# Four transformer layers on eight cores: weight loads cut into pieces of 512 words, and a wait for four causal masks instead of eight

## The chip, the cores and the metric

The kernel runs on the eight cores of one Trainium2 chip. Each core has TensorE (matrix products), VectorE, ScalarE, GpSimd and SyncE (here it only issues DMAs), and 16 DMA engines that move data between HBM and the on-chip memory. All cores run the same program on different sequences and don't wait for each other. The metric is the device time of the slowest core in microseconds.

## The reference, cut to what matters

There are 64 sequences of 128 rows and 256 features, and for each a context of the same shape. Four layers follow one another:

```python
# layer 0: causal self-attention, cross-attention to ctx, MLP, three layernorms
z  = mha(x, x, Wq1, Wk1, Wv1, causal=True);  x1 = layernorm(x + z)
z  = mha(x1, ctx, Wq2, Wk2, Wv2);            x2 = layernorm(x1 + z)
x  = layernorm(x2 + relu(x2 @ fc1.T + b) @ fc2.T + b)
# layer 1: rmsnorm, rotary attention with 16 heads of 64 (4 for keys), gated MLP with 1024 columns
# layer 2: layernorm, attention with 16 heads of 16, output product, residual
# layer 3: scores multiplied by a mask, clipped at 50, softmax, output product, layernorm
```

In layer 0's first attention a score counts only where the key's column is not behind the query's row (`cols[None, :] > cols[:, None]` is set to minus infinity). Each core loads all weights once.

## The kernel before

**Tiling and stages.** A core has 8 sequences (`B`), four of them in flight (`G`). A sequence passes five attentions, numbered 0 to 4 (`a`), with the products and norms in between. The steps of the four engines are listed in `ORDERS`, one string for each engine, as `name.a.u.b` (`b` is the sequence); each engine walks its list. Semaphores hold the engines together: `ready(w)` makes TensorE wait for the load that holds weight `w`, `once` leaves a wait out if a higher one has been made on the same engine.

**Weights.** All weights stand side by side in one tensor `w_sb` of 128 partitions. `WEIGHTS` gives their widths in words per partition, `LOADS` groups neighbours into ten loads, each with one semaphore `w_<load>`:

```python
LOADS = [("q0", "q0", "q0"), ("k0", "k0", "k0"), ("v0", "v0", "v0"), ("second", "qk1", "fc2"), ("third", "q2", "kv2"),
         ("o2", "o2", "o2"), ("gate", "gate", "up"), ("down", "down", "down"), ("fourth", "qk3", "o3"),
         ("last", "qk4", "o4")]
```

Their widths are 512, 512, 512, 2560, 3072, 2048, 4096, 2048, 2048 and 2048 words (2 KB to 16 KB in a partition). SyncE's program issues them through `fetch`, the first four at the start, and each later one when TensorE has finished a certain `keys` step (`keys_made`), so that the loads are spread over the first 80 us. Between them it issues the inputs of the first four sequences, constants and rows of norms (`rows_sb`, in three parts: early, middle, late).

**Masks.** GpSimd makes eight masks at the start, in a loop over `before_key` (four blocks) and then `after_query` (four blocks), each with an increment of semaphore `causal`. TensorE adds them to the scores of attention 0 with matmuls against an identity. `by_query` (step `nat`) makes the scores by query and uses `before_key`; `flip`, later, makes them transposed and uses `after_query`. Both call `causal_blocks`. Between the two, VectorE takes the maxima of the first scores (L1180, `words`).

**Names in the profile.** L620, L648 and L634 are the three groups of matmuls of a `nat` step (penalty, masks, scores), L673, L648 and L656 those of a `flip` step, L684 `lift`, L692 `shift`, L539 all products with weights, L531 transposes, L1006 the masks on GpSimd, L1149 a layernorm's first operation on VectorE, L1332 the weight loads.

Of the kernel before, what the change touches and what calls it, by code (L numbers as in the profile page):

```python
# [35 lines left out]
R = 4  # L36
# [27 lines left out]
def offsets(items):  # L64

    at, out = 0, {}
    for name, width in items:
        out[name] = (at, width)
        at += width
    return out, at  # L70


W_OFF, W_ALL = offsets(WEIGHTS)
# [216 lines left out]
LOADS = [("q0", "q0", "q0"), ("k0", "k0", "k0"), ("v0", "v0", "v0"), ("second", "qk1", "fc2"), ("third", "q2", "kv2"),  # L290
         ("o2", "o2", "o2"), ("gate", "gate", "up"), ("down", "down", "down"), ("fourth", "qk3", "o3"),
         ("last", "qk4", "o4")]


def load_of(w):

    return next(n for n, first, last in LOADS if W_OFF[first][0] <= W_OFF[w][0] <= W_OFF[last][0])
# [48 lines left out]
def build(nc, x_d, ctx_d, xT_d, ctxT_d, mask1_d, mask3_d, w_d, rows_d, cols_d, consts_d, out_d):  # L346
# [3 lines left out]
    with es:  # L350
        def sb(name, shape, dt=fp32):
            return es.enter_context(nc.sbuf_tensor(name, shape, dt))
# [3 lines left out]
        w_sb = sb("w_sb", [P, W_ALL])  # L356
# [43 lines left out]
        before_key = sb("before_key", [P, R, P], bf16)  # L400
# [31 lines left out]
        def sem(name):  # L432
            if name not in names:
                names[name] = es.enter_context(nc.semaphore(name))
            return names[name]
# [31 lines left out]
        def once(eng, semaphore, value):  # L467

            if passed.get((id(eng), id(semaphore)), 0) < value:
                eng.wait_ge(semaphore, value)  # L470
                passed[id(eng), id(semaphore)] = value
# [40 lines left out]
        def tensor_program(pe):  # L512
            def ready(w):

                once(pe, sem(f"w_{load_of(w)}"), 16)

            def begin(name, b):

# [47 lines left out]
            def queries(a, b):  # L566
                inputs_ready(a, b)
                w = f"qk{a}" if a else "q0"
                ready(w)
                src = actT[:, b % G, 0:2, :] if a else actT[:, b % G, 2:4, :]  # L570
                end(transposed(begin(f"m{a}", b), w, 0, src), f"m{a}", b)

            def keys(a, b):
                g = b % G
                if a == 4:
                    once(pe, *loaded("ctxT", b))
                else:
                    inputs_ready(a, b)
                w, first = (f"qk{a}", D) if a else ("k0", 0)
                ready(w)  # L580
                src = ctxT[:, g, :, :] if a == 4 else actT[:, g, 2:4, :]
                ps = begin(f"sv{a}", b)
                transposed(ps, w, first, src)
                ready(f"v{a}")
                end(product(ps[:, D:2 * D], lambda c: src[:, c, :], lambda c: W(f"v{a}")[:, c, :], C),
                    f"sv{a}", b)
# [9 lines left out]
            def rows_of(r):  # L596
                return slice(32 * r, 32 * r + 32)
# [41 lines left out]
            def causal_blocks(mask):  # L639

                once(pe, sem("picked"), 1)
                once(pe, sem("causal"), 2 * R)
                for r in range(R):
                    cols = slice(32 * r, 32 * r + 32)
                    for u in range(U):
                        out = scores_ps[:, u, :].rearrange("p (k s) -> p k s", k=HU)[:, :, cols]
                        same = ident_b[rows_of(u), rows_of(u)].unsqueeze(1).to_broadcast([32, HU, 32])
                        nc.tensor.matmul(out, mask[rows_of(u), r, :], same, start=False, stop=False,  # L648
                                         skip_group_check=True)
# [18 lines left out]
            def flip(a, b):  # L668

                once(pe, sem("scored"), U * (TURN_OF[a, b] + 1))  # L670
                if a < 2:
                    for u in range(U):
                        nc.tensor.matmul(scores_ps[:, u, :], pen[rows_of(u), b % G, :],  # L673
                                         pick[rows_of(u), :, :].rearrange("p k s -> p (k s)"), start=True, stop=False,
                                         skip_group_check=True)
                if a == 0:
                    causal_blocks(after_query)
                transposed_scores(a, b, False).then_inc(sem("flipped"), 1)
# [648 lines left out]
        with nc.Block() as block:  # L1327
            @block.sync
            def _(sp):
                def fetch(name, first, last):  # L1330
                    at, end = W_OFF[first][0], sum(W_OFF[last])
                    sp.dma_start(w_sb[:, at:end], w_d[:, at:end]).then_inc(sem(f"w_{name}"), 16)  # L1332

                def keys_made(a, b):

# [2 lines left out]

                sp.dma_start(actT[:, 0, 2:4, :], xT_d[0]).then_inc(sem("xT_zero"), 16)
                fetch(*LOADS[0])  # L1340
                sp.dma_start(consts[:, 0:SMALL], consts_d[:, 0:SMALL]).then_inc(sem("su_small"), 16)
                fetch(*LOADS[1])
                fetch(*LOADS[2])
                sp.dma_start(consts[:, SMALL:ROPE], consts_d[:, SMALL:ROPE]).then_inc(sem("su_cols"), 16)
# [174 lines left out]
```

## Time and profile before

| | us |
|---|---|
| three timed runs | 516.72 (median), 513.57, 517.91 |
| the profiled execution, its own time | 518.26 |
| its span on the slowest core, core 7 | 516.4 |
| its spans on the eight cores | 509.6 to 516.4 |

The profile is taken by the hardware on one execution, for every core. A span runs from a core's first to its last instruction. A timeline lists instructions in order of time, neighbours of one kind merged, and in square brackets how long the engine had been idle before and what ended that; "issue" means that no semaphore did. "PE" is TensorE, "DVE" VectorE, "ACT" ScalarE, "POOL" GpSimd, "SP" SyncE. The granted clock is given as a share of the full 2.4 GHz.

### The profile page before, as it was taken

How to read it: one execution, taken by the hardware profiler on the slowest of the kernel's cores; microseconds unless marked ns; L12 is line 12 of the kernel's file. 1: busy time of each engine (PE TensorE's matmuls, PEld its weight loads, DVE VectorE, ACT ScalarE, POOL GpSimd, SP SyncE). 2: the span in 40 equal slices, each digit the busy share in tenths (PEclk: the TensorE clock that was granted, in tenths of full speed). 3: DMA queues.
4: the chain of work that ended last, by engine and by line, in shares of the span. 5: the costliest groups of instructions: out<-in, count | busy, mean ns of one | idle time of the engine just before them, and what ended most of it. 6: DMA issues, size and time to landing. Idle time of an engine off the chain costs nothing.

```text
span 516.4 us, 15306 instructions; the slowest of 8 cores (509.6 to 516.4 us)
## 1 busy us (share of the span) xinstructions
PE 492.5 (95%) x6294; PEld 418.1 (81%) x6294; DVE 308.3 (60%) x1035; ACT 298.0 (58%) x882; POOL 186.3 (36%) x362
## 2 busy tenths in 40 slices
PE   8799698999999999999999999999999999999993
PEld 5678586899798899888887887797989889798872
DVE  0577758896533334545688888876854263443476
ACT  2445255477785524567856755576577348537792
POOL 4212212578933301001512442556654524101072
PEclk9999889999999999999999999999999999999998
DMA  7465535000000100010000000000000000000001
GB/s 191 149 162 148 165 126 204 1 1 13 18 11 1 48 11 11 12 32 22 27 13 23 18 2 13 1 4 1 1 3 2 1 3 0 1 2 3 1 1 42
DMA packets 10309, 19.22 MB, mean 37 GB/s; under 512 B 1024, under 2 KB 8448, under 8 KB 9344
## 3 DMA queue, kind: packets, MB, share of 16 engines
q1 hardware_dynamic: 10240, 18.25, 11.8%
q8 instruction: 50, 0.82, 0.7%
q14 instruction: 19, 0.16, 0.1%
HBM read 17.20 MB, written 1.05 MB: 35 GB/s over the span
## 4 chain that ended last, share of the span: by engine, by line
PE 78%; DVE 12%; issue 3%; ACT 3%; POOL 2%; DMA 1%; SPq 0%; POOLq 0%; DVEq 0%
PE gen_ps L539 46%; PE gen_ps L531 9%; PE scores_ps L656 5%; PE scores_ps L634 5%; PE gen_ps L710 4%; DVE words L1180 4%; PE gen_ps L722 3%; PE scores_ps L630 3%; ACT probT L854 2%; PE scores_ps L692 1%; DMA consts<-consts_dram 1%; PE scores_ps L620 1%; POOL rstd L980 1%; DVE xs L1152 1%; PE scores_ps L648 1%
## 5 line engine op out<-in xcount | busy, mean ns | idle before, releaser
L539 PE MATMUL gen_ps<-actT,w_sb 128*128 128x128 f32 x1344 | 170.3, 279 | 4.9 <-issue 3.1
L539 PEld LDWEIGHTS gen_ps<-actT,w_sb 128*128 128x128 f32 x1344 | 161.3, 194 | 10.3 <-issue 5.7
L980 POOL TENSOR_TENSOR rstd<-ve,consts 128x1 f32<-128x1 f32 x56 | 32.5, 583 | 146.2 <-DVE ve L1142 113.7
L1180 DVE TENSOR_REDUCE words<-scores_ps 128x4 f32<-128x512 f32 x96 | 60.6, 682 | 39.5 <-PE scores_ps L634 39.4
L854 ACT ACTIVATE probT<-scores_ps 128x512 f32<-128x512 f32 x96 | 51.2, 606 | 40.1 <-PE scores_ps L692 40.1
L539 PE MATMUL gen_ps<-w_sb,actT 128*128 128x256 f32 x224 | 59.5, 389 | 1.0 <-ACT actT L917 0.7
L539 PE MATMUL gen_ps<-w_sb,wide 128*128 128x256 f32 x256 | 57.8, 381 | 0.0
L1067 POOL TENSOR_SCALAR prob<-prob,rden 128x128 f32<-128x128 f32 x128 | 45.8, 378 | 27.0 <-DVE rden L1240 27.0
L539 PEld LDWEIGHTS gen_ps<-w_sb,wide 128*128 128x128 f32 x256 | 47.6, 190 | 6.5 <-ACT wide L830 0.3
L861 ACT ACTIVATE prob<-prob,negmax 128x128 f32<-128x128 f32 x128 | 49.6, 395 | 5.5 <-DVE negmax L1170 5.5
L830 ACT ACTIVATE wide<-gen_ps 128x512 f32<-128x512 f32 x48 | 28.4, 598 | 29.9 <-PE gen_ps L710 20.9
L539 PEld LDWEIGHTS gen_ps<-w_sb,actT 128*128 128x128 f32 x224 | 38.9, 193 | 5.7 <-ACT actT L917 1.0
L1026 POOL TENSOR_SCALAR probT<-probT 128x512 f32<-128x512 f32 x32 | 19.6, 627 | 49.3 <-DVE probT L1177 49.3
L656 PE MATMUL scores_ps<-wide,plainT 32*128 32x256 f32 x512 | 35.3, 390 | 0.3 <-ACT wide L879 0.3
L1170 DVE CUSTOM_DVE_ANT_0 prob<-scores_ps,mask 128x128 f32<-128x128 f32 x128 | 28.6, 283 | 10.0 <-PE scores_ps L630 9.0
L710 PE MATMUL gen_ps<-probT,v 128*32 128x128 f32 x1024 | 34.2, 275 | 0.2 <-ACT probT L857 0.2
L710 PEld LDWEIGHTS gen_ps<-probT,v 128*32 128x32 f32 x1024 | 26.1, 109 | 5.7 <-issue 3.0
L634 PE MATMUL scores_ps<-plainT,wide 32*128 32x128 f32 x768 | 27.3, 279 | 0.0
L656 PEld LDWEIGHTS scores_ps<-wide,plainT 32*128 32x128 f32 x512 | 23.4, 184 | 4.5 <-issue 2.2
L879 ACT ACTIVATE wide<-gen_ps,head_bias,consts 128x128 f32<-128x128 f32 x64 | 24.1, 464 | 4.1 <-PE gen_ps L539 4.0
L634 PEld LDWEIGHTS scores_ps<-plainT,wide 32*128 32x128 f32 x768 | 23.6, 187 | 3.1 <-issue 2.8
L1053 POOL TENSOR_TENSOR wide<-wide 128x256 f32<-128x256 f32 x32 | 23.1, 745 | 6.5 <-DVE wide L1214 6.5
(125 smaller groups left out, 800.5 us busy)
## 6 DMA issues: line engine op xcount, KB each, us to landing
w_sb<-weights_dram SPq DMA_DIRECT2D x4, 1024.0 KB, 7.0
w_sb<-weights_dram SPq DMA_DIRECT2D x1, 2048.0 KB, 11.2
w_sb<-weights_dram SPq DMA_DIRECT2D x1, 1536.0 KB, 9.1
w_sb<-weights_dram SPq DMA_DIRECT2D x1, 1280.0 KB, 12.6
out_dram<-res SPq DMA_DIRECT2D x8, 128.0 KB, 1.7
w_sb<-weights_dram SPq DMA_DIRECT2D x3, 256.0 KB, 5.2
actT<-xT_dram SPq DMA_DIRECT2D x5, 128.0 KB, 2.6
rows_sb<-rows_dram SPq DMA_DIRECT2D x1, 640.0 KB, 6.9
```

Source lines behind the costliest of these rows:

```text
L531: last = nc.tensor.transpose(ps[:, k * P:(k + 1) * P], src, ident)
L539: last = nc.tensor.matmul(ps, lhsT(c), rhs(c), start=(c == 0), stop=(c == chunks - 1))
L634: last = nc.tensor.matmul(scores_ps[:, u, at], qT[rows, g, k // PAIR, k % PAIR, :], plainT[rows, g, k // PAIR, :], start=(a == 3), stop=Tr ...
L656: last = nc.tensor.matmul(scores_ps[:, u, c * PAIR * S:(c + 1) * PAIR * S], plainT[rows_of(u), g, c, :], qT[rows_of(u), g, c, :, :].rearra ...
L710: last = nc.tensor.matmul(ps[32 * k:32 * k + 32, u * S:(u + 1) * S], v16[:, b % G, HU * u + k, :], probT[:, slot, u, k, :], start=True, st ...
L830: release(nc.scalar.activation(dst, take(act, name, b)[:, 0:width], ACT.Copy), name, b)
L854: ins = nc.scalar.activation(probT[:, slot, u, :, :], scores_ps[:, u, :], ACT.Exp)
L861: ins = nc.scalar.activation(prob[:, u, k, :], prob[:, u, k, :], ACT.Exp, scale=-1.0, bias=negmax[:, u, k:k + 1], accum_out=den[:, u, k:k ...
L980: nc.gpsimd.tensor_tensor(dst, src, const("expo")[:, 0:width], ALU.pow)\
L1067: ins = nc.gpsimd.tensor_scalar(prob[:, u, k, :], prob[:, u, k, :], rden2[:, u, k:k + 1], 0.0, ALU.mult, ALU.add)
L1170: ins = nc.vector.tensor_tensor_reduce(out=prob[:, u, k, :], in0=ps[:, k, :], in1=mask1[:, g, :], scale=-1.0, scalar=3.4e38, op0=ALU.add, ...
L1180: ins = nc.vector.tensor_reduce(top[:, u, :], ps, AX.X, ALU.max, negate=True)
```

## The change

A load is now cut into pieces of at most 512 words, each a DMA of its own with 16 increments on the load's semaphore; TensorE waits until all pieces of the load have counted. And the first use of the causal masks waits for `R` = 4 increments, the second for all 8.

```diff
+PIECE = 512
+
+
+def pieces(first, last):
+
+    at, end = W_OFF[first][0], sum(W_OFF[last])
+    return [(x, min(x + PIECE, end)) for x in range(at, end, PIECE)]
+
+
+def landed(load):
+
+    name, first, last = next(l for l in LOADS if l[0] == load)
+    return 16 * len(pieces(first, last))
...
             def ready(w):
 
-                once(pe, sem(f"w_{load_of(w)}"), 16)
+                load = load_of(w)
+                once(pe, sem(f"w_{load}"), landed(load))
...
                 once(pe, sem("picked"), 1)
-                once(pe, sem("causal"), 2 * R)
+                once(pe, sem("causal"), R if mask is before_key else 2 * R)
...
                 def fetch(name, first, last):
-                    at, end = W_OFF[first][0], sum(W_OFF[last])
-                    sp.dma_start(w_sb[:, at:end], w_d[:, at:end]).then_inc(sem(f"w_{name}"), 16)
+                    for at, end in pieces(first, last):
+                        sp.dma_start(w_sb[:, at:end], w_d[:, at:end]).then_inc(sem(f"w_{name}"), 16)
```

SyncE's queue before, from the mask of attention 2 over the loads of o2, of gate and up, and of down:

```order
L1360 DMA mask<-mask_dram 128x4x128 [waits bank_full0]
L1332 DMA w_sb<-weights_dram 128x2048
L1332 DMA w_sb<-weights_dram 128x4096 [waits bank_full1]
L1332 DMA w_sb<-weights_dram 128x2048 [waits bank_full1]
L1367 DMA rows_sb<-rows_dram 128x1024
```

And the same place now:

```order
L1376 DMA mask<-mask_dram 128x4x128 [waits bank_full0]
L1348 DMA w_sb<-weights_dram 128x512 x4
L1348 DMA w_sb<-weights_dram 128x512 [waits bank_full1]
L1348 DMA w_sb<-weights_dram 128x512 x7
L1348 DMA w_sb<-weights_dram 128x512 [waits bank_full1]
L1348 DMA w_sb<-weights_dram 128x512 x3
L1383 DMA rows_sb<-rows_dram 128x1024
```

Only the first piece of a load waits for TensorE's progress; the others follow it. Line numbers are higher by 16.

TensorE's queue before, from the first scores of the first sequence to its flipped scores:

```order
L620 MATMUL scores_ps<-pen,pick 128x128 x15
L648 MATMUL scores_ps<-ident_b,before_key 128x4x32 [waits causal]
L648 MATMUL scores_ps<-ident_b,before_key 128x4x32 x15
L634 MATMUL scores_ps<-plainT,wide 128x128 x16
L539 MATMUL gen_ps<-actT,w_sb 128x128 x4
L673 MATMUL scores_ps<-pick,pen 128x512 [waits scored]
L673 MATMUL scores_ps<-pick,pen 128x512 x3
L648 MATMUL scores_ps<-ident_b,after_query 128x4x32 x16
```

And the same place now:

```order
L636 MATMUL scores_ps<-pen,pick 128x128 x15
L664 MATMUL scores_ps<-ident_b,before_key 128x4x32 [waits causal]
L664 MATMUL scores_ps<-ident_b,before_key 128x4x32 x15
L650 MATMUL scores_ps<-plainT,wide 128x128 x16
L555 MATMUL gen_ps<-actT,w_sb 128x128 x4
L689 MATMUL scores_ps<-pick,pen 128x512 [waits scored]
L689 MATMUL scores_ps<-pick,pen 128x512 x3
L664 MATMUL scores_ps<-ident_b,after_query 128x4x32 [waits causal]
L664 MATMUL scores_ps<-ident_b,after_query 128x4x32 x15
```

The order is the same; a second wait for `causal` stands before the `after_query` matmuls, and the first one asks for less.

## Rows read from the trace of the kernel before

**Rows 1.** Page, busy time of the engines: busy us (share of the span) xinstructions.
```profile
PE 492.5 (95%) x6294; PEld 418.1 (81%) x6294; DVE 308.3 (60%) x1035; ACT 298.0 (58%) x882; POOL 186.3 (36%) x362
```

**Rows 2.** Spans and mean granted clock of the cores.
```profile
core 0: 509.6 us, clock 0.995
core 1: 513.5 us, clock 0.992
...
core 6: 511.7 us, clock 0.995
core 7: 516.4 us, clock 0.989
```

**Rows 3.** Timeline of TensorE, core 7: start us, us, instruction, count [idle before].
```profile
14.58 0.41 PE L620 MATMUL scores_ps<-pen,pick 32*128 32x128 bf16 x16 [0.49 <-issue]
16.04 0.40 PE L648 MATMUL scores_ps<-ident_b,before_key 32*128 32x128 bf16 x16 [1.05 <-POOL after_query L1006]
...
39.45 1.11 PE L539 MATMUL gen_ps<-actT,w_sb 128*128 128x128 f32 x8
...
58.04 0.23 PE L684 MATMUL gen_ps<-ident_b,words 128*128 128x128 bf16 x1 [0.38 <-DVE words L1192]
61.41 1.87 PE L539 MATMUL gen_ps<-actT,w_sb 128*128 128x128 f32 x8 [3.14 <-issue]
...
67.47 0.55 PE L620 MATMUL scores_ps<-pen,pick 32*128 32x128 bf16 x16
```

**Rows 4.** Timeline of TensorE, core 0, the same steps.
```profile
57.28 0.23 PE L684 MATMUL gen_ps<-ident_b,words 128*128 128x128 bf16 x1 [0.38 <-DVE words L1192]
...
61.05 0.40 PE L620 MATMUL scores_ps<-pen,pick 32*128 32x128 bf16 x16 [0.31 <-ACT probT L854]
```

**Rows 5.** Windows, cores 7, 0, 6: busy time by engine, granted clock, DMA share, GB/s.
```profile
61.00:67.60 6.60, 6.19 (x44) 4.94 (x47) 1.45 (x6) 3.18 (x8) 0.94 (x3) 0.50 0.03 10
...
78.00:83.00 5.00, 4.29 (x92) 3.58 (x93) 3.97 (x12) 3.12 (x9) 1.74 (x3) 1.00 0.04 13
...
78.00:83.00 5.00, 3.99 (x54) 3.53 (x58) 2.94 (x8) 3.10 (x9) 1.44 (x3) 0.68 0.22 93
```

**Rows 6.** Timeline of TensorE, core 3, the last of sixteen matmuls.
```profile
52.47 0.28 PE L692 MATMUL scores_ps<-lifted,pick 32*128 32x128 bf16 x1 [2.88 <-issue]
```

**Rows 7.** Page, DMA queue (packets, MB, share) and issues (KB, us to landing).
```profile
q8 instruction: 50, 0.82, 0.7%
...
w_sb<-weights_dram SPq DMA_DIRECT2D x1, 2048.0 KB, 11.2
...
w_sb<-weights_dram SPq DMA_DIRECT2D x3, 256.0 KB, 5.2
...
rows_sb<-rows_dram SPq DMA_DIRECT2D x1, 256.0 KB, 12.2
```

**Rows 8.** DMA queues: core 7 in 54:59 and 59:60, core 3 in 50:51.
```profile
q1 hardware_dynamic: 81, 1.33, 93.7%
...
q8 instruction: 1, 0.02, 5.7%
...
q8 instruction: 1, 0.02, 5.6%
```

**Rows 9.** Weight loads' issues (ns min/median/max), and one row of SyncE's timeline, core 7.
```profile
L1332 SPq DMA_DIRECT2D w_sb<-weights_dram x10: 327/428/1010, 1.2 to 77.2; - x10
...
6.92 1.10 SPq L1351 DMA_DIRECT2D rows_sb<-rows_dram  x1
```

**Rows 10.** Timeline of VectorE, core 7, first reader of the early rows.
```profile
33.62 0.48 DVE L1149 SCALAR_TENSOR_TENSOR zn<-res,mv,rows_sb 128x256 f32<-128x256 f32 x1
```

**Rows 11.** Chain that ended last, core 7 from 10 to 25 us: start us, us, what.
```profile
12.02 0.72 POOL before_key L1006
...
15.27 0.72 POOL after_query L1006
...
17.46 2.50 DVE words L1180 x4
```

## Prediction

> **What bounds the kernel now.** I read the profile from the outside in. The page first: TensorE is busy 492.5 of 516.4 us [rows 1], so over the whole span there is little to win except the holes in TensorE's row and the stretches at the lower clock. Next the cores: the kernel's time is that of the slowest core, 516.4 us on core 7, while core 0 runs the same program in 509.6 us [rows 2]. Cores 2, 4 and 6 lie below 511.8, core 6 the highest of them, cores 1, 3, 5 and 7 between 513.5 (core 1) and 516.4. So up to 6.8 us of the time are not the program's work but something that strikes some cores. Then TensorE's timeline on core 7 beside core 0, to find where the lag arises, and the chain of waits for the start.
>
> Core 7 lies 0.76 us behind core 0 at 58.04 (core 0: 57.28), and 6.42 us behind at the next block of scores, 67.47 against 61.05 [rows 3, 4]. In between stands one hole: TensorE idle for 3.14 us before 61.41, put down to "issue", which means that it waited for no semaphore the profile shows [rows 3]. Behind the hole its granted clock is 0.50, the 1.2 GHz level, from 61.0 to 67.6 us [rows 5], so the hole costs 3.1 us and the low clock after it another 2.5 (6.42 - 0.76 - 3.14) to 3.3 (half of 6.6). Core 3 has the same kind of hole, 2.88 us before 52.47, in the middle of sixteen equal matmuls [rows 6], where no data dependence can begin.
>
> What ends the hole? The queue named "instruction" carries 50 packets, 0.82 MB, 16 KB each [rows 7]. TensorE executes 6294 matmuls and 6294 weight loads [rows 1], that is 12,588 / 50 = 252 per packet: this queue brings TensorE's program. On core 7 no such packet ran between 54 and 59 us, while the big load of gate and up filled the 16 DMA engines to 93.7%; one ran between 59 and 60, and TensorE resumed at 61.41 [rows 3, 8]. On core 3 the packet came between 50 and 51, at the end of the load before that one, and TensorE resumed at 52.47 [rows 6, 8]. My reading: a page of TensorE's instructions waits on one DMA engine behind the whole share that this engine has of a weight load. For the gate load a share is 2048 KB / 16 = 128 KB, in eight rows of 16 KB.
>
> **The change part by part.**
>
> *Pieces.* The first three loads are already 512 words wide and stay as they are; the other seven become 35 DMAs, so 28 are added. The words moved are the same, a wait counts all pieces of a load, so no matmul can start earlier on a part. What changes is the size of one DMA's share of an engine: for gate and up from 128 KB to 16 KB. If the engine turns to the instruction queue between DMAs, the wait falls from the drain of 128 KB (54 to 59 us, about 5 us) to an eighth, about 0.6 us, and the hole goes. If it does not turn there, the hole stays. I take the first, since the packets that were late came when a whole load ended and not at random. The lower bound of the gain is zero; below zero is the rival further down. The upper bound is the lag of core 7 behind the best core, 6.8 us.
>
> The Trainium skill, page "DMA: Bandwidth & Descriptors", section "Queues, rings and completion order", says that each engine goes round-robin between its queues and drains a whole packet, of about 9 to 17 descriptors, from one before it switches. Eight rows and a completion make nine, so by that rule the pieces do cut the wait to an eighth, and the sum is the one I take.
>
> Once the hole is gone, what is late next? Cores 2, 4 and 6 show it. They have no such hole, but a short low-clock stretch: core 6 has clock 0.68 over 78 to 83 us, where core 0 has 1.00 with the same program [rows 5], and it ends 2.1 us later [rows 2]. Nothing in the change touches the data that TensorE waits for there. So I set the odd cores at the level of the even ones with that stretch: the slowest core at 511.7 us instead of 516.4, a gain of 4.7 us.
>
> *The cost of more DMAs.* SyncE spends 0.33 to 1.01 us on the issue of a weight load, and 1.10 on the slowest row near them [rows 9]. Of what queues behind the added issues on SyncE, the first is rows_early and mask3, behind four added pieces of the second load: at most 4 x 1.10 = 4.4 us later. rows_early landed at 6.92 + 12.2 = 19.1 us [rows 7, 9], and its first reader is the layernorm at 33.62 [rows 10], so 14.5 us of slack hide it. The second load is first used at 39.45 [rows 3] and was issued at 5.87. Even if its five pieces moved one after the other at the 5.2 us that a 256 KB load took [rows 7], they would be in at about 5.9 + 26 = 32 us. The pieces of gate and up, eight times 5.2, would be in at 94 us, and later loads wait for TensorE's progress before they are issued. I take zero for all of this; if the cover were gone, TensorE would wait the difference.
>
> Against the change speaks the Trainium skill's same page, section "Rules for kernel authors", which asks for at least 1 MiB per DMA for full bandwidth; here a piece is 256 KB. By that rule the loads end later, which costs only what exceeds the slack above, so the sum stays.
>
> *The causal masks.* On core 7 the first scores wait 1.05 us before 16.04 [rows 3]. The chain shows why: GpSimd makes eight masks one after another, the four of before_key until 12.74, the four of after_query until 15.99, and TensorE starts at 16.04 although it needs only the first four [rows 11]. With the wait at four, those matmuls start as soon as the previous 16 end, at 14.58 + 0.41 = 14.99. VectorE's four reductions follow directly (17.46), end at 19.96, and TensorE's next scores follow those [rows 11], so the whole chain moves up, and from there on all waits are relative to each other. The new wait for eight masks stands before the after_query matmuls, due about 1 us before 19.96, three microseconds after GpSimd is done; nothing queues behind it for long. GpSimd's program is unchanged. Gain 1.0 us on core 7; cores whose first transposed inputs came later gain less, down to nothing, so for the slowest core I take 0.9 (0 to 1.05).
>
> **The sum.** The profiled execution took 518.26 us with a span of 516.4, so 1.9 us lie around the span. It stands above all three timed runs (median 516.72, 513.57 to 517.91). Forecast span: 516.4 - 4.7 - 0.9 = 510.8; with 1.9 around it, 512.7. A second way to the same number: the fastest timed run, 513.57, is what a run without the hole would give (511.7 + 1.9 = 513.6), and 513.6 - 0.9 = 512.7. I read the spread of the three runs as the hole being there or not, in larger and smaller form. The forecast is **512.7 us**, 0.8% under the median of before. A measurement of this kernel can tell about 1% from no change.
>
> **The rivals.**
>
> *Rival 1: the hole stays.* The instruction packet may wait for all that is queued ahead on the engine, not for one DMA, or the hole has a cause unrelated to the loads. Then only the masks help: 516.7 - 0.9 = 515.8. For it speaks that a request may already stand behind several pieces, because SyncE can issue a piece in 0.33 to 0.43 us [rows 9]. Against it, that the packets came when one load ended. The Trainium skill, page "Runtime: NRT & Kernel Launch", section "Instruction fetch mechanics", calls the refill in 16 KiB blocks mostly hidden; taken alone this would make the hole something else and lead to this rival. The trace agrees on the 16 KB, but the hole in the middle of sixteen equal matmuls does not look hidden. Chance 0.17.
>
> *Rival 2, slower: the wait grows.* If the packet waits for the whole queue, and shorter rows keep the queue full longer, a core that now misses one page misses two: one behind the load of o2, as core 3 did, and one behind gate and up, as core 7 did. This costs one more hole with its low clock, at most the 6.4 us less 0.8 between the two timelines [rows 3, 4], so 516.7 - 0.9 + 5.7 = 521.5, and 522.4 if the masks bring nothing. It decides when the pieces of one load keep every engine busy from before a fetch until the page before it is used up. The 93.7% in the gate load [rows 8] shows no great reserve, but on core 0 the same loads went by with no hole at all. Chance 0.06.
>
> *Rival 3: the low clock near 78 us goes too.* Core 0 shows that it can [rows 5]. Shifting the work by a microsecond, or DMA that is spread otherwise, might spare all cores. Then all lie near core 0: 509.6 + 1.9 - 0.5 = 511.0. Chance 0.17.
>
> **How the numbers follow.** Forecast 0.60, rival 1 0.17, rival 2 0.06, rival 3 0.17. The range runs from rival 3 to rival 1 with the unknown of the mask term: 510.8 to 516.3, which leaves out rival 2 and some of the edges. Faster by over 1% means under 511.55: most of rival 3, and a part of the forecast case, whose lower end touches it: 0.28. Slower by over 1% means over 521.9: half of rival 2 and what I haven't thought of: 0.05. Within 1%: 0.67.
>
> **What would show it.** In the changed kernel's profile: the first before_key matmuls directly behind the ones before them, near 15.0 us, with no idle time; no TensorE hole of over 1 us put down to "issue" between 45 and 65 us on any core; instruction packets in the midst of the gate load and not only at its end; odd and even cores within some 2 us of each other; clock 1.00 outside a stretch near 77 to 83 us and the last microseconds. I'd be wrong on the mechanism if the holes stay while the loads are in pieces, and wrong on the price if the holes go and the slowest core still lies above 514 us, which would mean that the clock or another wait takes the gain back.

## The result: 513.0 us, and where the time came from

The changed kernel took 513.02 us (median of 18 runs), the kernel before 515.57 us (median of 18 runs beside them). The ratio is 0.9957, with a 95% interval of 0.9937 to 0.9977. The forecast was 512.7. The gain was forecast as 4.0 us against the median known then, 516.72; measured it is 0.43% of 515.57, 2.2 us (1.2 to 3.2). A few runs of both kernels, with a disturbed die, are in these two medians but neither in the ratio nor in the medians and counts by core below.

The profiled execution of the changed kernel took 512.07 us. The page's row of busy time answers to [rows 1]:

```profile
PE 490.8 (96%) x6294; PEld 417.2 (82%) x6294; DVE 307.4 (60%) x1035; ACT 298.3 (58%) x882; POOL 187.1 (37%) x362
```

The work is the same, 6294 matmuls. The busy time is 1.7 us lower and the span 6.1; each page shows the slowest core, which is core 2 now and was core 7. The spans, against [rows 2]:

```profile
core 0: 508.1 us, clock 0.996
core 1: 509.6 us, clock 0.995
core 2: 510.3 us, clock 0.995
...
core 7: 507.8 us, clock 0.996
```

Core 7, the slowest before, is the fastest now, and all eight lie between 507.8 and 510.3. TensorE's timeline on core 7, start us, us, instruction, count, [idle before], against [rows 3]:

```profile
13.46 0.41 PE L636 MATMUL scores_ps<-pen,pick 32*128 32x128 bf16 x16 [0.57 <-issue]
13.69 0.41 PE L664 MATMUL scores_ps<-ident_b,before_key 32*128 32x128 bf16 x16
...
17.64 0.39 PE L689 MATMUL scores_ps<-pick,pen 32*128 32x512 bf16 x4 [1.52 <-DVE words L1196]
17.87 0.39 PE L664 MATMUL scores_ps<-ident_b,after_query 32*128 32x128 bf16 x16
...
55.42 0.23 PE L700 MATMUL gen_ps<-ident_b,words 128*128 128x128 bf16 x1 [0.38 <-DVE words L1208]
55.49 1.11 PE L555 MATMUL gen_ps<-actT,w_sb 128*128 128x128 f32 x8
...
59.19 0.41 PE L636 MATMUL scores_ps<-pen,pick 32*128 32x128 bf16 x16 [0.31 <-ACT probT L870]
```

Two things are to be seen. The before_key matmuls follow at once, without the 1.05 us of idle time, and the after_query ones need no wait of their own. And the products at 55.49 follow `lift` at once, where 3.14 us of idle time stood before. From `lift` to the next block of scores it now takes 3.77 us (55.42 to 59.19), as on core 0 before [rows 4]; on core 7 it had been 9.43 [rows 3]. So core 7's 8.6 us are made up of 5.7 at the hole, 2.6 before it (`lift` at 58.04 then, at 55.42 now) and 0.3 behind it. Of the 2.6, some 1.2 are the masks (5.43 us from the first of these matmuls to the flipped scores then, 4.18 now) and 1.1 an earlier start (13.46 instead of 14.58), which neither part of the change explains: the first three loads are the same. No core of this profile has an idle stretch of 0.7 us or more put down to "issue". Before, cores 1, 3, 5 and 7 had one of 2.01 to 3.14 us.

The windows of core 7, and of core 2 as the slowest (us, busy time of PE, PEld, DVE, ACT and POOL, granted clock, DMA share, GB/s), against [rows 5]:

```profile
61.00:67.60 6.60, 6.43 (x99) 5.39 (x97) 6.08 (x20) 4.64 (x10) 1.28 (x2) 1.00 0.65 200
78.00:83.00 5.00, 5.00 (x105) 4.22 (x107) 4.08 (x11) 2.52 (x8) 1.26 (x2) 1.00 0.18 65
...
78.00:83.00 5.00, 4.66 (x84) 4.32 (x88) 2.43 (x7) 2.28 (x7) 0.71 (x1) 0.66 0.49 171
```

The clock behind the former hole is 1.00. The low-clock stretch near 80 us, which stood on cores 2, 4 and 6 in this window before, is now on cores 2 and 3 (0.66 over the window), and they are the two slowest, 510.3 and 510.1.

The DMA queues of core 7 in 54:59 (packets, MB, share), against the first row of [rows 8]:

```profile
q1 hardware_dynamic: 658, 1.19, 90.9%
q8 instruction: 1, 0.02, 1.2%
```

The gate load still keeps the engines 90.9% busy, and moves nearly as much, 1.19 MB against 1.33. The instruction packet in this window began only in 58:59, near the end of the load, and it is not the one that was late before: that one came in 47:48, before the load began. A packet in the midst of the pieces of gate and up, which run from 51 to 60 us there, can be seen on core 6, in 53:54:

```profile
q8 instruction: 1, 0.02, 5.8%
```

The page still counts 50 of them, 0.82 MB; they come at other moments. SyncE's timeline on core 7 shows what the pieces cost in issues, against [rows 9]:

```profile
5.76 3.50 SPq L1348 DMA_DIRECT2D w_sb<-weights_dram  x5
9.31 0.45 SPq L1367 DMA_DIRECT2D rows_sb<-rows_dram  x1
...
40.94 19.73 SPq L1348 DMA_DIRECT2D w_sb<-weights_dram  x16
```

The early rows are issued at 9.31 instead of 6.92, inside the bound of 4.4 us. TensorE waited for no weight load on core 7, and on other cores for at most 0.76 us, for one of the first. One wait of the start is left, for the inputs of sequences 1 to 3, here on core 5:

```profile
11.10 1.16 PE L555 MATMUL gen_ps<-actT,w_sb 128*128 128x128 f32 x8 [1.76 <-DMA actT<-xT_dram]
```

### The profile page after: what moved, and what is told of

Read it like the earlier page. It is cut to its first block, busy times and chain, and to the rows that moved or that the text cites. A ratio compares the mean times of both kernels' runs of the same rounds, so it can differ in the third digit from the quotient of the medians.

```text
span 510.3 us, 15334 instructions; the slowest of 8 cores (507.8 to 510.3 us)
## 1 busy us (share of the span) xinstructions
PE 490.8 (96%) x6294; PEld 417.2 (82%) x6294; DVE 307.4 (60%) x1035; ACT 298.3 (58%) x882; POOL 187.1 (37%) x362
## 3 DMA queue, kind: packets, MB, share of 16 engines
HBM read 17.20 MB, written 1.05 MB: 36 GB/s over the span
## 4 chain that ended last, share of the span: by engine, by line
PE 79%; DVE 11%; ACT 3%; issue 2%; POOL 2%; DMA 1%; SPq 0%; POOLq 0%; DVEq 0%
PE gen_ps L555 47%; PE gen_ps L547 9%; PE scores_ps L672 5%; PE gen_ps L726 5%; PE scores_ps L650 4%; DVE words L1196 4%; PE gen_ps L738 3%; PE scores_ps L646 3%; ACT probT L870 2%; DMA actT<-xT_dram 1%; PE scores_ps L708 1%; PE scores_ps L636 1%; POOL rstd L996 1%; DVE xs L1168 1%; DVE st L1156 1%
## 5 line engine op out<-in xcount | busy, mean ns | idle before, releaser
L895 ACT ACTIVATE wide<-gen_ps,head_bias,consts 128x128 f32<-128x128 f32 x64 | 24.1, 464 | 4.1 <-PE gen_ps L555 4.0
```

## The experiments

The theory: a weight load keeps packets of the instruction queue back, TensorE runs out of instructions, and pieces cure it. It has forms. In one a packet waits for one DMA's share of its engine only (A1 in the expectations), in another the turn is counted in descriptors (A3), in a third it waits for all that is queued ahead (A4). The rivals: the masks bring the gain, or row length does. The experiments ran on three chips in sets of four, each set beside its own runs of the kernel before.

| kernel | runs | median us | ratio to before (95%) | slowest core, median | cores over 514 us |
|---|---|---|---|---|---|
| before, first set | 28 | 515.59 | | 513.8 | 15 of 224 |
| pieces only | 11 | 513.72 | 0.9973 (0.9949 to 0.9997) | 511.8 | 0 of 88 |
| masks only | 12 | 514.75 | 0.9989 (0.9964 to 1.0014) | 512.95 | 4 of 96 |
| short rows, one DMA | 12 | 515.88 | 1.0003 (0.9978 to 1.0029) | 514.1 | 8 of 96 |
| 16 neighbouring partitions per DMA | 6 | 529.6 | 1.0278 (1.0237 to 1.0319) | 527.8 | 48 of 48 |
| before, second set | 29 | 515.5 | | 513.6 | 15 of 232 |
| burst in pieces | 10 | 514.32 | 0.9971 (0.9945 to 0.9996) | 512.45 | 0 of 80 |
| burst whole | 9 | 516.51 | 1.0018 (0.9994 to 1.0042) | 514.6 | 8 of 72 |
| every eighth partition per DMA | 9 | 514.96 | 0.999 (0.9966 to 1.0013) | 513.2 | 3 of 72 |
| pieces of 256 words | 10 | 514.5 | 0.9991 (0.9967 to 1.0015) | 512.65 | 3 of 80 |
| before, third set | 24 | 516.32 | | 514.45 | 16 of 192 |
| changed kernel again | 9 | 513.48 | 0.9961 (0.9938 to 0.9983) | 511.6 | 0 of 72 |
| pieces of 1024 words | 11 | 515.49 | 0.9985 (0.9961 to 1.001) | 513.4 | 4 of 88 |
| input of sequence 1 first | 7 | 513.32 | 0.9945 (0.9926 to 0.9964) | 511.5 | 0 of 56 |
| the same, pieces of three loads | 10 | 513.47 | 0.995 (0.9931 to 0.9968) | 511.9 | 0 of 80 |

The last column counts cores over the runs of the second column. It is the plainest sign of the holes: the kernel before has some 7 such cores in 100 (46 of 648), the kernels with pieces of 512 words, for all loads or for three, none of 504 (with the 128 of the changed kernel's first runs). Since the time is that of the slowest of eight cores, a rare lag of one core moves the median.

**Pieces only.** The changed kernel with the first use of the masks waiting for all eight:

```diff
-                once(pe, sem("causal"), R if mask is before_key else 2 * R)
+                once(pe, sem("causal"), 2 * R)
```

> The changed kernel with the first scores again waiting for all eight masks: weight loads in pieces of 512 words, nothing else. Theory A (TensorE's instruction packets wait behind an engine's share of one whole weight load): no TensorE hole of over 1 us put down to issue between 45 and 65 us on any core, spans within about 2.5 us of each other and 4 to 5 us under before's slowest in a profile, in the timed runs about 1.5 to 2 us under before. Theory B (the holes come and go by chance, the masks brought the gain): time as before within 0.5 us, holes as before.

It gained 0.27% (1.4 us) by the ratio and 1.9 us between the medians. No core of its profile has an issue hole.

**Masks only.** The kernel before with that one line of the change:

```diff
-                once(pe, sem("causal"), 2 * R)
+                once(pe, sem("causal"), R if mask is before_key else 2 * R)
```

> Before's whole loads, with the wait for four masks alone. Theory A: holes of 2 to 3 us stay on some cores between 45 and 65 us, the first scores start near 15.0 us instead of 16.0, time 0.5 to 1.0 us under before. Theory B: 2.5 us under before, as with the whole change.

It gained 0.11% (0.6 us) by the ratio, which by itself is not told from nothing, and 0.84 us between the medians. The two parts add up to the whole, as far as intervals of 0.25% to either side can tell: 0.27 + 0.11 = 0.38% against 0.43 and 0.39% in the two measurements of the changed kernel. A hole remains, on one core of the profile. On TensorE's timeline of core 5, and in the DMA queues of the same core in 57:58:

```profile
59.52 1.05 PE L539 MATMUL gen_ps<-actT,w_sb 128*128 128x128 f32 x8 [1.73 <-issue]
```

```profile
q8 instruction: 1, 0.02, 5.7%
```

The packet is through some 1.5 us before TensorE resumes, as before [rows 3, 8].

**Short rows, one DMA.** Each load is one DMA as before, but its rows in a partition are cut into 2 KB by a source padded every 512 words:

```diff
-                    sp.dma_start(w_sb[:, at:end], w_d[:, at:end]).then_inc(sem(f"w_{name}"), 16)
+                    sp.dma_start(w_sb[:, at:end].rearrange("p (n w) -> p n w", w=512),
+                                 w_d[:, at // 512:end // 512, 0:512]).then_inc(sem(f"w_{name}"), 16)
```

> Before with the masks as before and each weight load still one DMA, but read from a source padded after every 512 words, so that it moves in rows of 2 KB as the pieces do, with the same 128 KB share per engine for gate and up. Theory A1 (the engine turns to the instruction queue between DMAs): holes as before, time as before within 1 us. Theory A2 (it turns by bytes or by rows of a packet, so that short rows are what helps): no holes, time as with the pieces alone.

Nothing was gained, and cores 0, 1, 2 and 7 have holes of 1.52 to 2.61 us. TensorE's timeline of core 0, and then its DMA queues in 46:49 and 49:50:

```profile
51.69 0.25 PE L692 MATMUL scores_ps<-lifted,pick 32*128 32x128 bf16 x1 [2.61 <-issue]
```

```profile
q1 hardware_dynamic: 396, 0.79, 88.7%
...
q8 instruction: 1, 0.02, 5.9%
```

No packet ran in 46:49; on core 3, which has no hole, one ran in 44:45. So it is not the length of the rows that helps in the changed kernel, but that a load is several DMAs. The Trainium skill, page "DMA: Bandwidth & Descriptors", section "Queues, rings and completion order", lets an engine turn to another queue after a packet of some 9 to 17 descriptors; with the rows in 2 KB that alone should have shortened the wait. The trace does not bear that out: 396 packets of 2 KB, some 25 on each engine, passed in 3 us with no instruction packet among them.

**Sixteen neighbouring partitions per DMA.** Rows at full length, a load over 512 words in eight DMAs:

```diff
-                    sp.dma_start(w_sb[:, at:end], w_d[:, at:end]).then_inc(sem(f"w_{name}"), 16)
+                    rows = P if end - at == 512 else 16
+                    for p in range(0, P, rows):
+                        sp.dma_start(w_sb[p:p + rows, at:end], w_d[p:p + rows, at:end])\
+                            .then_inc(sem(f"w_{name}"), 16)
```

> Before with the masks as before and each weight load over 512 words cut across partitions: eight DMAs of 16 partitions with full-length rows of up to 16 KB, so 16 KB per engine and DMA for gate and up as with the pieces of 512 words. Theory A1: no holes, time as with the pieces alone. Theory A2: holes as before, since the rows are as long as before.

The share of one DMA is as small as in the changed kernel (16 KB for gate and up), and the kernel is 2.8% slower. Core 0's DMA queues in 54:56 (the first row), 65:70 (the second) and 70:71, and its TensorE:

```profile
q8 instruction: 1, 0.02, 5.7%
...
q1 hardware_dynamic: 78, 0.59, 94.5%
...
q8 instruction: 1, 0.02, 10.6%
```

```profile
73.72 0.37 PE L539 MATMUL gen_ps<-actT,w_sb 128*128 128x128 f32 x1 [6.85 <-issue]
```

The loads move 0.59 MB in 5 us, 118 GB/s, half of what the pieces do (1.19 MB in 5 us), so the queue stays full from 54 to 80 us. No instruction packet began between 56 and 70, while a dozen more DMAs were issued; 15 us lie between the two. This was the experiment that the slower rival had asked for, and it contradicts my mechanism in its narrow form: a small share per DMA does not suffice when the queue never empties.

**Burst in pieces and burst whole.** If the packet waits for all that is queued, loads issued in a row must bring the holes back. In both kernels the loads of o2, of gate and up, and of down go out together. The first has the pieces (and the masks' wait for eight), the second is the kernel before:

```diff
                 keys_made(1, 0)
...
                 fetch(*LOADS[5])
-                keys_made(1, 1)
                 fetch(*LOADS[6])
-                keys_made(1, 2)
                 fetch(*LOADS[7])
```

> Pieces of 512 words, masks as before, and the loads of o2, of gate and up, and of down issued one after the other without waiting for TensorE's progress between them: 16 pieces in a row behind the mask of attention 2. An engine's share of them is 256 KB, but no DMA's share is over 16 KB. Theory A1 (the engine gives the instruction queue a turn after each DMA): no holes. Theory A4 (an instruction packet waits for all that is queued on its engine at that moment; pieces help because SyncE feeds them at 0.4 to 0.5 us each, hardly faster than an engine moves them): the backlog grows, by about 16 x 0.75 - 16 x 0.45 = 5 us at the end, so some cores get holes of 1 to 4 us between 45 and 65 us, and the time rises by 2 to 5 us over pieces alone.

> The same burst with whole loads: three DMAs with shares of 64, 128 and 64 KB per engine, issued at once. Theory A1: an instruction packet waits for one load at most, 5 us, holes of 1 to 4 us on more cores than before, time up by 1 to 4 us. Theory A4: it waits for the whole queue of 256 KB, 10 us or more, holes of 5 to 8 us on all cores, time up by 5 to 12 us. If the holes have no relation to the loads: time and holes as before.

In pieces the burst costs nothing that the ratio shows, 0.9971 beside 0.9973 for pieces only, where the third form (A4) had asked for 2 to 5 us; but three cores have holes of 0.90 to 1.73 us. Core 4's DMA queues in 52:55 and 56:57, and its TensorE:

```profile
q1 hardware_dynamic: 497, 0.90, 98.5%
...
q8 instruction: 1, 0.02, 7.3%
```

```profile
59.02 1.30 PE L555 MATMUL gen_ps<-actT,w_sb 128*128 128x128 f32 x6 [1.73 <-issue]
```

So a packet can be too late in a queue that is kept full, even when it is full of small DMAs. With whole loads, the third form had asked for holes of 5 to 8 us on all cores. There is one, on core 7. Its issues in 43:45 (KB, us to landing), its queues in 48:49 and 58:59, and its TensorE:

```profile
w_sb<-weights_dram SPq DMA_DIRECT2D x1, 2048.0 KB, 16.7
```

```profile
q8 instruction: 1, 0.02, 5.6%
...
q8 instruction: 1, 0.02, 5.7%
```

```profile
60.60 1.05 PE L539 MATMUL gen_ps<-actT,w_sb 128*128 128x128 f32 x8 [1.49 <-issue]
```

All three loads are queued by 45.5, the gate load lands 16.7 us after its issue, and two instruction packets ran in between. The first form had asked for holes on more cores than before and 1 to 4 us more; the ratio of 1.0018 is not told from nothing. A packet does not wait for everything that is queued. Neither simple rule fits both kernels.

**Every eighth partition per DMA.** As with sixteen neighbours, but each DMA takes every eighth partition:

```diff
-                    sp.dma_start(w_sb[:, at:end], w_d[:, at:end]).then_inc(sem(f"w_{name}"), 16)
+                    step = 1 if end - at == 512 else 8
+                    for p in range(step):
+                        sp.dma_start(w_sb[p:P:step, at:end], w_d[p:P:step, at:end])\
+                            .then_inc(sem(f"w_{name}"), 16)
```

> As the run with 16 partitions per DMA, but every eighth partition instead of 16 neighbours, so that the engines write to rows spread over the whole memory; loads over 512 words are eight DMAs with full-length rows. The earlier run moved only 130 to 150 GB/s in the loads, which could be due to the neighbouring partitions. If the rate comes back to 250 GB/s or more: theories A1 and A4 expect no or few holes, as with pieces of 512 words; a theory A3 (the turn is counted in descriptors, so that eight short DMAs in a row are one turn) expects holes as before. If the rate stays low, A1 expects none and A4 long ones again.

No hole between 45 and 65 us on any core, but one of 0.92 us on core 0 at 25 us and one on core 2, behind the transfers of constants and of the middle rows (issued at 24.1 and 24.5 us), before the third weight load is issued at all:

```profile
32.96 0.55 PE L531 MATMUL gen_ps<-consts,wide 128*128 128x128 f32 x3 [2.03 <-issue]
```

The ratio, 0.999, is 2.9% better than with sixteen neighbours, at the same size of a DMA. The loss of that kernel came from which partitions a DMA takes. This one moves its loads at 173 GB/s (in a window in which the engines were 77% busy) to 218 (at 97%). That is neither the rate of before nor that of the neighbours, so the run decides little between the forms.

**Pieces of 256 words.** The changed kernel with `PIECE = 256`.

> The changed kernel with pieces of 256 words instead of 512 (76 weight DMAs instead of 38). No holes by every theory; SyncE issues 38 more DMAs of 0.35 to 0.5 us, the first weights need two DMAs each, so the start is 0.5 to 1 us later. Time 0 to 1.5 us over the changed kernel, that is 1 to 2.5 us under before.

No issue hole, yet 0.9991. On core 7, the slowest of the profile, the start pays. SyncE and TensorE of core 7:

```profile
4.93 0.43 SPq L1361 DMA_DIRECT2D actT<-xT_dram  x1
```

```profile
12.71 2.08 PE L555 MATMUL gen_ps<-actT,w_sb 128*128 128x128 f32 x8 [3.13 <-DMA actT<-xT_dram]
```

And the window behind it, 12.71 to 18.98, on the same core:

```profile
12.71:18.98 6.27, 6.27 (x25) 5.69 (x26) 1.14 (x5) 0.66 (x2) 2.77 (x6) 0.50 0.97 270
```

The first three loads are now two DMAs each, and the inputs of sequences 1 to 3 are issued at 4.93 us instead of 3.50. TensorE waits 3.13 us for them, and behind the wait its granted clock is 0.50, so eight matmuls take 2.08 us instead of 1.16. The first flipped scores of core 7 begin at 23.17 instead of 17.64, those of the other cores at 18.35 to 21.20.

**Pieces of 1024 words.** The changed kernel with `PIECE = 1024`.

> The changed kernel with PIECE = 1024: loads of 2048 words and more go in DMAs of 1024 words (32 KB on each DMA engine), 3 of them for the third load, 4 for gate and up. Theory A (a packet of TensorE's instructions waits for a bounded stretch of the DMAs ahead of it, so the size of one DMA decides): 32 KB still are a quarter of the gate load's share, a wait of some 1 to 1.5 us that TensorE's stock of instructions covers; no hole over 1 us put down to issue, 513 us as with 512. Theory B (it is only the number of gaps in the queue, so that twice the size makes twice the wait and some of it shows): holes of 0.5 to 1.5 us on one to three cores, 513.5 to 515.

It gained 0.15% (not told from nothing) where 512 words gained 0.39% on the same chip (the two intervals overlap), and it has cores over 514 us again, 4 of 88. TensorE of core 6, and its queues in 57:58:

```profile
60.78 1.05 PE L555 MATMUL gen_ps<-actT,w_sb 128*128 128x128 f32 x8 [1.22 <-issue]
```

```profile
q8 instruction: 1, 0.02, 12.1%
```

The packet is not only late. Its share, 12.1% of 16 engines over 1 us, is 1.9 us on one engine, where the packets at 5.7% took 0.9. I read this as an engine that is shared while the packet runs. With one hole of 1.22 us on one core, the run fits the second theory of its expectation: twice the size, and some of the wait shows.

**The changed kernel again, and two attempts at a better one.** The changed kernel was run once more beside the next two. The first gives the input of sequence 1 a DMA of its own:

```diff
-                sp.dma_start(actT[:, 1:G, 2:4, :].rearrange("p g c s -> p g (c s)"),
-                             xT_d[1:G].rearrange("b p c s -> p b (c s)")).then_inc(sem("xT_first"), 16)
+                sp.dma_start(actT[:, 1, 2:4, :], xT_d[1]).then_inc(sem("xT_one"), 16)
+                sp.dma_start(actT[:, 2:G, 2:4, :].rearrange("p g c s -> p g (c s)"),
+                             xT_d[2:G].rearrange("b p c s -> p b (c s)")).then_inc(sem("xT_first"), 16)
```

The second cuts only three loads as well:

```diff
-    return [(x, min(x + PIECE, end)) for x in range(at, end, PIECE)]
+    step = PIECE if first in ("o2", "gate", "down") else end - at
+    return [(x, min(x + step, end)) for x in range(at, end, step)]
```

> The changed kernel itself, once more, on the same chip as the other three of this set, so that they can be compared with it. 513.0 us, 0.9957 of before as in its own runs (0.9937 to 0.9977), no hole of 0.7 us or more on TensorE put down to issue, on any core. A hole there would mean that the pieces make it rare and do not exclude it.

> The changed kernel, and the transposed input of sequence 1 gets a DMA of its own (128 KB) with its own semaphore, ahead of one DMA for sequences 2 and 3. In the changed kernel's profile TensorE waits 0.50 to 1.76 us on seven of the eight cores for the one DMA that brings all three. If that wait is for the bytes behind the first third, it shrinks to under 0.5 us, the first flipped scores start 0.3 to 1.3 us earlier than 17.64 to 19.14, and the kernel gains 0.5 to 1.0 us: 512.2 where the changed kernel has 513.0. Rival: the wait is for the weight loads and inputs queued ahead of it, then one more issue (0.4 us) delays what is behind it and nothing is gained: 513.0 to 513.5.

> The edit on the input of sequence 1, and pieces of 512 words only for the loads of o2, of gate and up, and of down; the second, third, fourth and last load go whole again. All holes over 1.5 us in the profile of before stood behind o2 or gate and up, so if each load harms only the instruction packets that fall into it, nothing returns: no issue hole over 1 us, and the time of the kernel with the input edit alone (512.2 to 513). If the whole loads of 3072 and 2048 words harm a packet in them too, holes of 1 to 3 us show near 25 to 45 or near 75 us on some cores, and 514 to 516 us.

The changed kernel repeated its gain (0.9961 after 0.9957) and again had no hole on any core. The input edit did what it says: the wait for the inputs is gone on all eight cores, and the first flipped scores begin at 17.77 to 18.30 us on seven of them (19.69 on core 6, whose start was slower), where the changed kernel on the same chip had 18.17 to 19.58. But of the expected 0.5 to 1.0 us the medians show 0.16 and the ratios 0.8, and the intervals overlap for the larger part. Part of it is given back at a new place, on four cores of the profile. TensorE of core 4, and its queues in 27:28:

```profile
30.31 0.55 PE L547 MATMUL gen_ps<-consts,wide 128*128 128x128 f32 x3 [1.49 <-issue]
```

```profile
q8 instruction: 1, 0.02, 12.7%
```

The packet took 2.0 us here as well. This hole lies behind the transfers of constants and of the middle rows, which the change never cut. With three loads in pieces the same place has a hole of 2.32 us on core 0 (before 31.32) and one of 1.49 on core 4, and none lies near 75 us, where the uncut fourth and last load go:

```profile
31.32 0.55 PE L548 MATMUL gen_ps<-consts,wide 128*128 128x128 f32 x3 [2.32 <-issue]
```

Both attempts stand at 0.9945 and 0.995, the changed kernel at 0.9961. They are not slower, and not shown to be faster.

## Why the prediction was right, and where its steps missed

*The hole comes from late instruction packets, and pieces remove it.* Right. It was shown from both sides: pieces alone and the changed kernel twice leave no hole on 24 cores of three profiles, and no core over 514 us; the masks alone leave a hole on one core of eight, the short rows in one DMA on four, and both have cores over 514 us. Rival 1, that the hole stays, fell with that. The traces also show that the holes belong to TensorE's supply of instructions and not to the work. Windows from the start to just before a hole count TensorE's matmuls and weight loads (the first two brackets) up to it, here for core 3 and core 7 of the kernel before, and for core 4 of the run with the input of sequence 1 first:

```profile
0.00:52.46 52.46, 43.11 (x725) 33.17 (x725) 28.53 (x96) 20.87 (x53) 15.67 (x32) 0.99 0.62 160
...
0.00:61.40 61.40, 51.03 (x851) 39.50 (x852) 36.08 (x119) 25.19 (x63) 18.86 (x38) 1.00 0.62 170
...
0.00:30.30 30.30, 25.02 (x345) 18.40 (x345) 11.73 (x40) 9.95 (x25) 9.23 (x19) 1.00 0.70 179
```

They stand behind 1450, 1703 and 690 instructions, 253 or three times 253 apart, as many as one packet brings. Every hole of 0.7 us or more after the first 20 us, on any core of the fourteen profiles, stands at one of seven such places. It fits a packet that falls due when TensorE passes one place and must be there when it reaches the next.

*That the weight load alone holds the packet back.* This is shown in part only. On core 0 before, TensorE passed the place at 1450 at 49.2 us, and a packet ran in 49:50, without delay. On core 7 it passed there at 49.95 us, and the packet came in 59:60. The gate load fills the engines from 54 us on, but from 51 to 54 they were free, and it did not come then either. On core 3 before, behind its hole, the next packet came in 57:58, and the engines had moved nothing from 51 to 57. The row of core 7's place, its queue in 51:54, and core 3's window:

```profile
0.00:49.95 49.95, 43.48 (x725) 33.47 (x725) 26.18 (x89) 20.88 (x53) 14.65 (x30) 1.00 0.62 163
...
q1 hardware_dynamic: 2, 0.01, 0.7%
...
51.00:57.00 6.00, 4.53 (x33) 3.58 (x37) 1.72 (x7) 2.95 (x8) 1.59 (x4) 0.57 0.00 0
```

So some 3 to 5 us of a delay can come from something that these traces do not name; a load adds to it.

*The wait falls from 128 KB to 16 KB because the engine turns to the other queue between DMAs.* Missed as a rule, and the wait of 0.6 us is not what the traces show. In the changed kernel core 6 had passed the place at 1450 at 48.7 us, and its packet came in 53:54, with 1636 instructions behind it:

```profile
0.00:53.44 53.44, 47.91 (x818) 37.25 (x818) 29.99 (x102) 24.00 (x61) 16.47 (x34) 1.00 0.59 164
```

It came 4.8 us after the place was passed, the engines were free for half of that, and 67 instructions later TensorE would have stopped. At this place the longest such delay on a profile's eight cores was 9.1 us before, 7.6 with the masks only, 6.1 with the short rows, 6.5 with 1024 words, 4.3 to 5.1 in the five profiles with 512 words and no burst, 7.3 in the burst in pieces, and 1.7 and 1.6 with 256 words and with every eighth partition. So the pieces cut the worst delay here to about half, to just inside what TensorE has in stock; they do not make every packet prompt. In the changed kernel the packet of a later place, at 2210, came 7.6 us late on core 5, and shows no hole only because TensorE took some 10 us for the instructions up to the next place. The rule fits the order of 512, 1024 and whole loads (0.9961, 0.9985 and 1 on one chip, with overlapping intervals). It does not fit the sixteen neighbours, where two packets lay 15 us apart with many small DMAs between them, nor the small holes of the burst in pieces. Rival 1's thought, that the packet waits for all that is queued, fails on the whole burst. What the runs bear out is less: with weight DMAs over all partitions, the worst delay at this place grows by and large with the size of one DMA, and it is longer when the loads follow each other without a pause. A count of the packets that an engine takes before it turns could not be had from these traces, and the exact rule stays open.

*The size of the hole term, 4.7 us.* This is the term that was mis-sized. Pieces alone brought 1.4 us by the ratio (0.2 to 2.6) and 1.9 between medians. The working in the prediction set the profiled execution, whose span of 516.4 had one of the longest lags, beside a median of three that was high too: 516.72, where 18 runs gave 515.57, and where the slowest core of the kernel before had medians of 513.6 to 514.45. The second way, from the fastest timed run as one without the hole, was the sounder of the two, as it needed no size of the hole. For the profile against the profile the sum held: 510.8 forecast and 510.3 measured. So the time was near because the forecast named a level (even cores, less the masks), not because it knew what the hole costs on average, and there is luck in how near: the gain from 516.72 was forecast as 4.0 us, and between the medians of 18 runs it is 2.6, from a kernel before that lies 1.15 us lower.

*The masks, 0.9 us.* Right. Idle time before the before_key matmuls went from 1.05 to none, and the first flipped scores began at 17.64 to 19.14 us over the cores, after 19.48 to 20.01; the middle of each range lies 1.4 us apart, the medians 1.0. Masks only gained 0.84 us between medians, with an interval of its ratio that holds 1. The new wait for eight masks held up nothing: those matmuls start 0.23 us behind their neighbours.

*More DMAs cost nothing.* Right at 512 words, as the cover named for it held. Five pieces took SyncE 3.50 us on core 7, and up to 5.66 on core 5, more than the bound of 4.4 + one issue; the slack of 14.5 us took it. The Trainium skill, page "DMA: Bandwidth & Descriptors", section "Rules for kernel authors", wants 1 MiB and more per DMA for full bandwidth. Here pieces of 256 KB moved 238 GB/s where the whole gate load moved 266 (1.33 MB in 5 us [rows 8]), a tenth less, and it cost nothing that shows. At 256 words the cover is gone at another place, which the prediction did not look at: the inputs of sequences 1 to 3, behind the first three loads, with up to 3.13 us of wait on one core.

*The wait could grow (rival 2).* Not in the changed kernel, but it is real: where loads keep the queue full for 25 us, core 0 has a hole of 6.85 us and the kernel takes 529.6. The point from which it decides was named rightly, that the engines stay busy from before a fetch until the page (one packet's instructions) before it is used up. What brings it about is not short rows but half the rate.

*The low clock near 78 us (rival 3).* It was not gone. It stood on cores 2, 4 and 6 before, on 2 and 3 in the changed kernel and on 4 and 5 in its second profile. So it moves from core to core, and in both profiles of the changed kernel the slowest core has it, as the forecast case assumed. The cores lay within 2.5 us of each other where some 2 were forecast.

## What to carry to other kernels

A hole of a few microseconds on an engine that the profile puts down to no semaphore, in the midst of equal instructions, is worth a look at the instruction queue: see when its packets ran, on a core with the hole and on one without. Cut large background transfers that keep the DMA engines busy for several microseconds into DMAs of some 256 KB, and leave time between the transfers, but not those that stand ahead of the first inputs, and let each DMA still spread over all partitions. Such holes strike single cores now and then, so judge the cure by how often a core lies above a limit over many runs, and size it from the median run, never from the one that was profiled.

## What the hardware showed that I had not expected

- DMAs of 16 neighbouring partitions ran at about half the rate: 118 GB/s at a share of 94.5%, where pieces over all 128 partitions moved 238 GB/s at 90.9%. DMAs of the same size over every eighth partition moved 218 GB/s at 97% and 173 at 77%. The engines looked no less busy at half the rate.
- TensorE's supply of instructions reaches some way ahead: in the whole burst an instruction packet of core 0 ran in 53:54, where in the kernel before one ran on that core in 49:50, with no hole on core 0 in either. Core 7 before, with its packet in 59:60 instead, had the hole of 3.14 us [rows 3, 8]. A delay of some 4 us shows nothing, one of 9 shows a third of itself: TensorE goes on for one packet's worth of instructions, some 253, before it stops.
- A SyncE issue of a 256 KB load takes 0.45 us in some places (two in 0.90 us at 2.08 on core 7, six in 2.69 at 31.09) and 0.70 in another (five in 3.50 us at 5.76), where core 5 took 1.13 (five in 5.66). It is not their number in a row that makes the difference.

```profile
2.08 0.90 SPq L1348 DMA_DIRECT2D w_sb<-weights_dram  x2
...
31.09 2.69 SPq L1348 DMA_DIRECT2D w_sb<-weights_dram  x6
```
